# A graph layer's head: square root on ScalarE, two evacuations of the first half, a split last piece

## The edit

Standard deviations come from a square root on ScalarE and a reciprocal on VectorE, not from GpSimd's power. VectorE normalises three tiles of each half and ScalarE one. The first half is transposed into two banks, evacuated in two pairs of tiles, and conv1 of it is two products of 256 columns; the products that put the bias row into the message banks come behind it. The bias row's high part is made by ScalarE, its low part by one VectorE instruction. There are 12 warm-up products for 17. `dif0` is formed before the sums of taps, the high part of the second half of `h` after `pair_ab`, `base_sum(2)` after the affinities. The reset gates take their hidden and content parts for both halves before the aggregates. The last of four pieces of the update is handled as two of 128 columns, and the last store is issued from ScalarE's queue. Table sets are chosen by two dummy activations, a square root at the start and an exponential ahead of the affinities.

```diff
-WARM_UP, WARM_STATS, WARM_VAR, WARM_RSTD = 13, 1, 1, 2
+WARM_UP, WARM_STATS, WARM_STD = 10, 1, 1
+LAST = PIECES[-1]
+PARTS = [(q, at) for q, at in enumerate(PIECES[:-1])] + [
+    (len(PIECES) - 1, slice(LAST.start + k * QB // 2, LAST.start + (k + 1) * QB // 2)) for k in range(2)]
+EVACUATIONS = [(0, slice(0, HALF // 2)), (0, slice(HALF // 2, HALF)), (1, slice(0, HALF))]
-        B_TRANS, ... = (0, 1), ...
+        B_TRANS, ... = (0, 6, 1), ...
...
 (GpSimd)
-            for k in range(2):
-                at = half_tiles(k)
-                pool.wait_ge(var_done, k + 1)
-                pool.tensor_tensor(rstd[:, at], var_eps[:, at], minus_half1[:, at], ALU.pow).then_inc(rstd_done, 1)
...
 (ScalarE)
-            act.wait_ge(brow_zero, 1)
-            act.dma_start(brow[0:2], bias_rows).then_inc(s_row, 16)
+            act.dma_start(brow[0:FEAT], bias_rows).then_inc(s_row, 16)
+            def deviation(k):
+                act.wait_ge(mom_done, k + 1)
+                act.activation(std[:, half_tiles(k)], moments[:, half_tiles(k), 1:2], ACT.Sqrt, bias=eps[:])\
+                    .then_inc(std_done, 1)
...
-            act.wait_ge(mean_done, 1)
-            centre(2)
-            centre(3)
-            act.wait_ge(rstd_done, 1)
-            scaled(2, 1)
-            scaled(3, 2)
-            act.wait_ge(mean_done, 2)
-            centre(7)
-            h_evac(0)
-            act.wait_ge(rstd_done, 2)
-            scaled(7, 3)
-            h_evac(1)
+            act.activation(set_of_sqrt[:], eps[:], ACT.Sqrt)
+            for k in range(2):
+                deviation(k)
+                act.wait_ge(mean_done, k + 1)
+                centre(HALF_TILES * k + 3)
+                if k == 0:
+                    act.wait_ge(s_row, 16)
+                    act.wait_ge(brow_zero, 1)
+                    act.activation(brow_hi[:], brow[:], ACT.Copy).then_inc(brow_hi_done, 1)
+                act.wait_ge(rstd_done, k + 1)
+                scaled(HALF_TILES * k + 3, k + 1)
+                for e in ((0, 1), (2,))[k]:
+                    h_evac(e)
...
+            act.activation(set_of_exp[:], eps[:], ACT.Exp)
             for b in range(CORE_B):
                 affinity(b)
...
+            act.wait_ge(y_done, len(PARTS))
+            act.dma_start(out[:, PARTS[-1][1]], final[:, PARTS[-1][1]]).then_inc(s_out[-1], 16)
...
 (VectorE)
+            def norm_scale(k):
+                dve.wait_ge(std_done, k + 1)
+                dve.reciprocal(rstd[:, half_tiles(k)], std[:, half_tiles(k)]).then_inc(rstd_done, 1)
+                dve.wait_ge(rstd_done, k + 1)
...
             norm_stats(2)
+            norm_scale(0)
+            for t in (0, 1, 2):
+                norm_apply(t)
+            dve.wait_ge(brow_hi_done, 1)
+            dve.scalar_tensor_tensor(minus_brow[:], brow_hi[:].bitcast(f32), ident[:, 1:2], brow[:], ALU.mult, ALU.subtract)\
+                .then_inc(brow_set, 1)
             norm_stats(3)
             norm_moments(1)
...
             h_hi_part(0)
             h_lo_part(0)
-            h_hi_part(1)
+            dve.wait_ge(pad_set, 1)
+            dve.wait_ge(c1_act, 1)
+            dve.tensor_tensor(dif0[:], shifted(c1[:, 0], UC), twice(c1[:, 1, :, 0:UC]), ALU.subtract).then_inc(d0_done, 1)
             dve.wait_ge(s_w2, 16)
             tap_sum(S01, 0, 1, s01_done)
             tap_sum(S23, 2, 3, s23_done)
-            dve.wait_ge(pad_set, 1)
-            dve.wait_ge(c1_act, 1)
-            dve.tensor_tensor(dif0[:], shifted(c1[:, 0], UC), twice(c1[:, 1, :, 0:UC]), ALU.subtract).then_inc(d0_done, 1)
...
+            h_hi_part(1)
             h_lo_part(1)
...
-            for q in range(len(PIECES)):
-                kept(q)
-                update(q)
+            for parts in ((0, 1), (2,), (3, 4)):
+                for p in parts:
+                    kept(p)
+                for p in parts:
+                    update(p)
...
 (TensorE)
-            pe.wait_ge(var_done, 1)
-            warm(WARM_VAR)
-            pe.wait_ge(rstd_done, 1)
-            warm(WARM_RSTD)
+            pe.wait_ge(std_done, 1)
+            warm(WARM_STD)
             pe.wait_ge(ident_set, 1)
-            transpose_x(0, 2)
-            pe.wait_ge(ones_r_set, 1)
-            pe.wait_ge(bias_set, 1)
+            transpose_x(0)
+            pe.wait_ge(s_first, 16)
+            conv1(0)
+            pe.wait_ge(minus_ones_set, 1)
+            pe.wait_ge(brow_set, 1)
             for q in range(2):
                 message_bias(q)
-            pe.wait_ge(s_first, 16)
-            conv1(0)
-            transpose_x(1, 1)
-            for q in range(2):
-                messages(q, 0)
+            messages(0, 0)
+            transpose_x(1)
+            messages(1, 0)
             conv1(1)
```

More of the change, by code:

```diff
@@ L62, in gnn_layer @@
         wse_sb, vcol = first_sb[:, 2 * P:2 * P + FEAT], first_sb[:, 2 * P + FEAT:FIRST]
-        brow, brow_hi, brow_low_row = sb("brow", [P, P]), sb("brow_hi", [P, P], f32r), sb("brow_low_row", [P, P])
-        brow_parts, ones_r = sb("brow_parts", [P, P], f32r), sb("ones_r", [P, P], f32r)
+        brow, brow_hi = sb("brow", [P, P]), sb("brow_hi", [P, P], f32r)
+        minus_brow, minus_ones = sb("minus_brow", [P, P], f32r), sb("minus_ones", [P, P], f32r)
         p_own, p_sum = sb("p_own", [P, QB]), sb("p_sum", [P, 2 * QB])
@@ L72, in gnn_layer @@
         ident, ones = sb("ident", [P, P]), sb("ones", [P, P])
-        minus_half = sb("minus_half", [P, TILES])
+        minus_half = sb("minus_half", [P, 2])
         scale_c, bias_c, tmp_c = sb("scale_c", [P, 2]), sb("bias_c", [P, 6]), sb("tmp_c", [P, 2])
@@ L79, in gnn_layer @@
         stats, moments = sb("stats", [P, TILES, 6]), sb("moments", [P, TILES, 2])
-        var_eps, rstd = sb("var_eps", [P, TILES, 1]), sb("rstd", [P, TILES, 1])
+        std, rstd, eps = sb("std", [P, TILES, 1]), sb("rstd", [P, TILES, 1]), sb("eps", [P, 1])
+        set_of_sqrt, set_of_exp = sb("set_of_sqrt", [P, 1]), sb("set_of_exp", [P, 1])
         minus_mean = sb("minus_mean", [P, TILES, 1])
@@ L102, in gnn_layer @@
         bank = [ctx.enter_context(nc.psum_tensor(f"bank{k}", [P, BANK], f32)) for k in range(8)]
-        B_TRANS, B_CONV1, B_MSG, B_SE, B_WARM = (0, 1), (2, 3), (4, 5), 6, 7
+        B_TRANS, B_CONV1, B_MSG, B_SE, B_WARM = (0, 6, 1), (2, 3), (4, 5), 6, 7
         B_GN = (4, 5)
@@ L107, in gnn_layer @@
         B_R, B_IN, B_Z = (4, 5), (2, 0), (3, 1, 7, 6)
-        s_x, s_out = [sem(f"s_x{g}") for g in range(GROUPS)], [sem(f"s_out{q}") for q in range(len(PIECES))]
+        s_x, s_out = [sem(f"s_x{g}") for g in range(GROUPS)], [sem(f"s_out{q}") for q in range(len(PARTS))]
         s_first, s_row, s_w2, s_wg, s_mask, s_res = (
             sem(n) for n in ("s_first", "s_row", "s_w2", "s_wg", "s_mask", "s_res"))
-        pool_chain, ident_set, half_set, ones_set, ones_r_set, pad_set = (
-            sem(n) for n in ("pool_chain", "ident_set", "half_set", "ones_set", "ones_r_set", "pad_set"))
+        pool_chain, ident_set, half_set, ones_set, eps_set, pad_set = (
+            sem(n) for n in ("pool_chain", "ident_set", "half_set", "ones_set", "eps_set", "pad_set"))
         rows_done, minus_rows_done, twice_rows_done, base_f_done = (
@@ L117, in gnn_layer @@
         affine_chain, scale_pow = sem("affine_chain"), sem("scale_pow")
-        st_done, mom_done, var_done, mean_done, rstd_done, xn_done, ctr_done, xa_done = (
-            sem(n) for n in ("st_done", "mom_done", "var_done", "mean_done", "rstd_done", "xn_done", "ctr_done", "xa_done"))
+        st_done, mom_done, std_done, mean_done, rstd_done, xn_done, ctr_done, xa_done = (
+            sem(n) for n in ("st_done", "mom_done", "std_done", "mean_done", "rstd_done", "xn_done", "ctr_done", "xa_done"))
         tr_done, h_done, hh_done, hl_done, c1_mm, c1_act = (
@@ L140, in gnn_layer @@
                              "cand_done"))
-        rh_done, brow_zero, brow_hi_done, brow_low_done, bias_set, e_done, nk_done, y_done = (
-            sem(n) for n in ("rh_done", "brow_zero", "brow_hi_done", "brow_low_done", "bias_set", "e_done", "nk_done",
+        rh_done, brow_zero, brow_hi_done, brow_set, minus_ones_set, e_done, nk_done, y_done = (
+            sem(n) for n in ("rh_done", "brow_zero", "brow_hi_done", "brow_set", "minus_ones_set", "e_done", "nk_done",
                              "y_done"))
@@ L193, in _ @@
             sp.dma_start(res[:], x_chan).then_inc(s_res, 16)
-            for q, at in enumerate(PIECES):
-                sp.wait_ge(y_done, q + 1)
-                sp.dma_start(out[:, at], final[:, at]).then_inc(s_out[q], 16)
-            for q in range(len(PIECES)):
-                sp.wait_ge(s_out[q], 16)
+            for p, (q, at) in enumerate(PARTS[:-1]):
+                sp.wait_ge(y_done, p + 1)
+                sp.dma_start(out[:, at], final[:, at]).then_inc(s_out[p], 16)
+            for p in range(len(PARTS)):
+                sp.wait_ge(s_out[p], 16)
         @block.gpsimd
@@ L209, in _ @@
```

(122 more changed lines are left out.)

## What the kernel has to compute

```python
h = maximum(layernorm(x), 0)                          # x: 32 x 256 x 128
c = relu(bn1(conv1(h.T)))                             # 1 tap, 128 -> 128
x_conv = relu(bn2(conv2(c)) + h.T).T                  # 17 taps, 128 -> 128
s = h @ w_se.T + b_se                                 # 3 features
A = exp(-(|s_n|^2 + |s_m|^2 - 2 s_n.s_m)) * adj
x_nmp = A @ relu(h @ w_msg.T + b_msg)
gi = concat(x_conv, x_nmp) @ w_ih.T + b_ih;  gh = h @ w_hh.T + b_hh
r, z = sigmoid(gi_r + gh_r), sigmoid(gi_z + gh_z)
out = x + (1 - z) * tanh(gi_n + r * gh_n) + z * h
```

## The kernel as it stood

| what | value |
|---|---|
| time, median of 3 | 53.32 us (53.22 to 53.36) |
| the profiled execution's own time | 52.83 us |
| its spans over the eight cores | 50.5 to 50.9 us, core 4 the longest |
| mean granted TensorE clock | 0.990 (core 0), 0.992 (core 2), 0.999 or 1.000 on the others |
| TensorE busy | 45.2 us, 89% |
| VectorE busy | 40.7 us, 80% |
| ScalarE busy | 25.2 us, 50% |
| GpSimd busy | 4.7 us, 9% |
| last TensorE product ends on core 4 | 47.1 us |

### Profiler output for the unedited kernel

The page is one execution under the profiler, slowest core; times in us unless marked ns, Lnnn a source line. Parts: engine busy times, 40 slices in busy tenths (PEclk is TensorE's granted clock), DMA queues, the critical chain, the costliest instruction groups (busy, mean ns, idle before and its releaser), DMA issues.

```text
span 50.7 us, 802 instructions; the slowest of 8 cores (50.5 to 50.9 us)
## 1 busy us (share of the span) xinstructions
PE 45.2 (89%) x282; PEld 39.0 (77%) x282; DVE 40.7 (80%) x100; ACT 25.2 (50%) x45; POOL 4.7 (9%) x14
## 2 busy tenths in 40 slices
PE   1999997999799999999999999999999999999000
PEld 1999854764688888899987999988888878998000
DVE  3239999968999999999999899999592494899810
ACT  0270667186999981899102930435405505753300
POOL 4400787400000000000000000000000000000000
PEclk9999999999999999999999999999999999999999
DMA  0499799941389870000000000000000000001441
GB/s 0 119 289 154 194 310 310 281 169 62 71 316 310 268 278 16 0 0 0 0 0 0 0 0 0 13 0 0 0 0 0 0 0 0 0 0 65 141 151 56
DMA packets 1879, 4.53 MB, mean 89 GB/s; under 512 B 210, under 2 KB 1364, under 8 KB 1620
## 3 DMA queue, kind: packets, MB, share of 16 engines
q1 hardware_dynamic: 1584, 4.23, 27.8%
q10 hardware_dynamic: 292, 0.26, 1.8%
HBM read 3.97 MB, written 0.52 MB: 88 GB/s over the span
## 4 chain that ended last, share of the span: by engine, by line
PE 66%; DMA 19%; DVE 4%; SPq 2%; issue 2%; ACT 1%; DVEq 0%
PE bank L592 44%; PE bank L597 19%; DMA w_raw<-w 19%; PE bank L653 2%; SPq L187 2%; DVE w_sum L385 1%; DVE dif L474 1%; ACT tz L284 1%; DVE cand L412 1%; DVE final L418 1%; SPq L188 1%; DVEq L417 0%
## 5 line engine op out<-in xcount | busy, mean ns | idle before, releaser
L602 PE MATMUL bank<-ones 128*128 128x128 f32 x34 | 5.8, 341 | 1.1 <-DVE ones L420 1.0
L602 PEld LDWEIGHTS bank<-ones 128*128 128x128 f32 x34 | 5.4, 251 | 1.2 <-DVE ones L420 1.0
L597 PE MATMUL bank<-dif,w_sum 128*128 128x256 f32 x16 | 3.9, 384 | 0.3 <-DVE dif L474 0.3
L592 PE MATMUL bank<-xa_hi,wa_hi 128*128 128x256 f32 x14 | 4.0, 285 | 0.0
L592 PE MATMUL bank<-xa_lo,wa_hi 128*128 128x256 f32 x14 | 4.0, 285 | 0.0
L592 PE MATMUL bank<-xa_hi,wa_lo 128*128 128x256 f32 x14 | 4.0, 284 | 0.0
L253 ACT ACTIVATE bank<-bank 128x512 f32<-128x512 f32 x4 | 2.1, 590 | 3.4 <-PE bank L653 3.4
L597 PE MATMUL bank<-mask,msg 128*128 128x256 f32 x16 | 3.6, 379 | 0.0
L597 PEld LDWEIGHTS bank<-dif,w_sum 128*128 128x128 f32 x16 | 2.9, 188 | 0.8 <-issue 0.4
L592 PE MATMUL bank<-xb_hi,wb_hi 128*128 128x256 f32 x12 | 3.5, 294 | 0.0
L592 PE MATMUL bank<-xb_hi,wb_lo 128*128 128x256 f32 x12 | 3.4, 286 | 0.0
(11 more groups left out here) (127 smaller groups left out, 126.2 us busy)
## 6 DMA issues: line engine op xcount, KB each, us to landing
w_raw<-w SPq DMA_DIRECT2D x1, 1088.0 KB, 9.5
mask<-mask_t SPq DMA_DIRECT2D x1, 1024.0 KB, 7.1
wg_raw<-wg SPq DMA_DIRECT2D x1, 576.0 KB, 10.4
res<-x_chan SPq DMA_DIRECT2D x1, 512.0 KB, 8.4
out<-final SPq DMA_DIRECT2D x4, 128.0 KB, 1.9
xt<-x_tok ACTq DMA_DIRECT2D x2, 128.0 KB, 3.5
xt<-x_tok SPq DMA_DIRECT2D x2, 128.0 KB, 2.9
first_sb<-first SPq DMA_DIRECT2D x1, 160.0 KB, 5.9
```

Source lines behind the costliest of these rows:

```text
L592: last = pe.matmul(out_, w, x, start=first and q == 0, stop=last_ and q == len(pairs) - 1)
L597: last = pe.matmul(out_, w, x, start=q == 0, stop=q == len(terms) - 1)
L602: pe.matmul(bank[B_WARM][:, 0:P], ones[:], ones[:], start=True, stop=True)
```

## Measured

Change in run time: +1.5%.

The changed kernel took 54.45 us (median of 5 executions, 53.89 to 55.53) beside 53.35 us (53.22 to 53.5) for the kernel before. The ratio is 1.015, with a 95% interval of 1.010 to 1.021: slower by 1.0 to 2.1%, where 51.8 us had been forecast. The ratio leaves out executions whose dies lie apart, so it is milder than the medians.

The account below looks back on a forecast made before the run. Core 4 was taken as held by its head until 14.09 us, then by TensorE almost without gaps to about 47.1 us, then the tail. 1.7 us off the head, perhaps 0.2 given back: 53.32 - 1.5 = 51.8 us, range 51.2 to 52.8.

Parts of the forecast that it names:

- strongest opposite: First half's scaling: ScalarE waits for the bias row, thinner products let TensorE's clock fall, 53.9 us; chance of slower 0.07.
- The head, 1.7 us earlier: Before the conv2 products: fewer warm-up products and no GpSimd power let them start near 12.4 us instead of 14.09.
- Taps and VectorE, a tie with perhaps 0.2 us given back: Taps summed by 12.3 us, just in time; VectorE's last low part near 19.6 us for products wanted near 19.7.
- The tail, 0.1 us at best: Updates and stores after TensorE's end: two smaller last parts bring about 0.1 us at best.
- The tables: ScalarE's load of the exponential's tables falls into 3.4 us in which it waits for the distances.

## Review

### Why the prediction was wrong

The kernel became slower (54.45 us beside 53.35) because TensorE's clock fell to its lower level on at least one core in every execution. The change had thinned TensorE's work between 6 and 8 us and made ScalarE wait there for a late bias row. On the slowest core of the profiled execution the row came at 7.77 us, TensorE idled 1.9 us, and the clock was 0.50 for about 3 us; the products of the 17-tap convolution started at 16.05 us, against 14.09 on the latest core before. With four warm-up products put into that gap, and the row still waited for, no core fell and the kernel took 53.13 us instead of 54.45. With the row equally late on one core of each of these two kernels, the products of the convolution started at 14.77 us without the fall and at 16.05 with it: the fall cost 1.28 us. With the row taken behind the first half instead, it took 52.63 us, 1.1% less than before.

- **The bias row's landing.** The forecast named this very course, the wait for the bias row and then the lower clock, as its strongest opposite, at 53.9 us, but gave slower only 7 in 100. This is the step that failed: the sum put nothing for the wait, nor for the clock behind it. It let ScalarE's tile, the fourth of the first half, be ready with the others near 6 us; the row landed at 5.7 to 7.8 us, and where it came last the conv2 products started at 16.05 us instead of the 12.4 forecast. The trace of before could not show that landing, since nobody waited for the 1 KB row there. But the diff made the transfer 16 times larger and put a wait for it into the chain; with the wait alone in the kernel before no core waited, with 32 rows seven of eight did.
- **One core was forecast, the slowest of eight is measured.** The first loads land up to 2 us apart on the cores of one execution (the row 4.0 to 6.1 us after its issue, conv1's weights 4.2 to 6.3 us). The row is not the only late one: on core 2 the first input load of the second half landed at 6.11 us. VectorE's order has its statistics ahead of the first half's reciprocal, so TensorE idled 1.76 us in front of the first half's transposes, and the conv2 products started at 14.20 us, though the clock did not fall there. In the kernel before no first load held TensorE itself in its trace: the warm-up products ended at 6.8 to 7.9 us, against 5.5 to 6.5 after. Fewer of them make the early cores faster and expose the late ones.
- **The head, 1.7 us earlier.** Too large even without lateness. On core 4, where the row came at 5.97 us, the gain was 1.0 us (14.09 to 13.08). conv1's first half did start 1.9 us earlier, as forecast (7.17 us). But its second half came at 10.29 us, not 9.8: TensorE's order has the bias products (0.46 us) and the first messages (0.44 us) ahead of the second half's transposes, and from there to the conv2 products it took 2.79 us, 2.58 before. Moreover core 4 was the latest core before; the median start of the conv2 products was 13.71 us before and 13.64 after.
- **Taps and VectorE, a tie with perhaps 0.2 us given back.** Nothing was given back. On core 4 VectorE's last low part ended at 20.05 us, ahead of the products that begin at 20.40. From the start of the conv2 products to the end of the span a core took 36.84 us before and 36.48 us after (medians of eight cores), 0.36 us less.
- **The tail, 0.1 us at best.** Of those 0.36 us, 0.13 us lie in TensorE's last long run of split products (11.26 to 11.13 us). From TensorE's end to the last result of VectorE core 4 took 1.48 us before and 1.37 us after, so that estimate was of the right size.
- **The tables.** The load for the exponential took 1.28 us, from 23.96 us on core 4, and its wait for the distances still had 1.3 us left: free, as forecast. The Trainium skill, page "ScalarE: Activation LUTs", section "What ACT_TABLE_LOAD costs", has about 1283 ns for the load itself; the trace agrees.

What the change is worth when no clock falls: executions without a fallen core (mean clock 0.968 or less) took 52.41 to 53.17 us with the row moved behind the first half, and 51.79 to 52.81 us (five executions, median 52.43) with the row's transfer at 2 rows. The forecast of 51.8 us lies at the lower edge of that.

Open: how much of the fall's frequency is due to the row's size. It was 5 of 5 executions with 32 rows and 3 of 8 with 2, which is suggestive and no more; that the small row lands earlier on most cores is seen in the traces, that it can be as late as 7.5 us too. That fewer warm-up products alone, without any wait for the row, would still cause some falls was seen only with the row moved behind the first half (2 of 10 executions); the wait was not taken out altogether.

### What to carry to other kernels

Warm-up products did two jobs here: they kept the clock up, and they hid how late the first loads landed on the worst core. Before shortening them, look at the landing of every first load on all cores, and at what TensorE has to do until its steady work begins. A wait moved into the chain must be priced with the size its transfer now has, not with a trace in which nobody waited for it. And when the slowest of eight cores is the metric, a mean clock of 0.967 on one core is a finding, even if seven others got faster.

### What the runs showed of the hardware

The length of the idle stretch alone does not tell whether the clock falls. In one execution of the changed kernel it fell on core 6, whose TensorE waited 1.93 us, and did not fall on core 2 (mean clock 1.000), whose TensorE waited 1.76 us. From core 2's chain, then from its timeline:

```profile
1.16 4.95 DMA xt<-x_tok
```

```profile
7.22 0.86 PE L636 MATMUL bank<-ident,xt 128*128 128x128 f32 x4 [1.76 <-DVE xt L393]
```

With the row taken behind the first half it fell on a core whose TensorE waited at most 0.93 us behind its first product (with 0.52 us of work between 5.5 and 7.0 us). And it stayed at 1.00 on core 4 of the changed kernel with a row transfer of 2 rows, whose TensorE waited 1.38 us and had nothing to do from 7 to 8 us (its stretches: window: length, then busy us and count of PE, PEld, DVE, ACT, POOL, then the granted clock, the DMA share and GB/s):

```profile
7.00:8.00 1.00, 0.00 (x0) 0.00 (x0) 0.14 (x1) 0.48 (x2) 0.00 (x0) 1.00 0.87 285
8.00:9.00 1.00, 0.70 (x3) 0.47 (x4) 0.96 (x7) 0.77 (x3) 0.00 (x0) 1.00 1.12 353
```

A row of 16 KB, issued at 1.65 us on the same queue behind two loads of 128 KB, took 4.0 to 6.1 us to land; the same row at 1 KB had landed by the time it was wanted (6.1 to 7.0 us) on all eight cores of the kernel before with the wait added. In the changed kernel the same 1 KB had landed by 6.0 us on seven cores of one trace, and only at about 7.5 us on the eighth.
